# Another start-up order for a recommender tower: four small fields picked for tile 1, and slot 1's squares dealt into slot 0's chain

### What does this kernel compute?

```python
e = stack([tbl_f[ids[:, f]] for f in range(24)], axis=1)        # 2048 x 24 x 16
X = e
for W in (W0, W1, W2):                                          # 64 outputs each
    X = einsum('bfd,bhd,fho->bod', e, X, W.reshape(24, X.shape[1], 64))
    outs.append(X.sum(axis=2))
h = concatenate(outs + [dense_ctx], axis=1)
y = relu(relu(h @ W_top1 + b_top1) @ W_top2 + b_top2) @ W_top3
```

### What was edited?

`PICKS_OF` becomes (6, 4): tile 1 picks four fields and gathers 20. VectorE splits and copies tile 0 ahead of building `wide`, `rows_of` and `fold`. Tile 1's picks go to `acc[0]` in two halves, the first behind `turn(0)`, the second in slot 0's chain. `keep_warm` adds two matmuls with an unused result. Slot 1's pair sums, squares and layer 1 move from `slot_zero` into the chain of slot 0, and `turn(1)` moves behind the first two contractions of slot 1.

```diff
-PICKS_OF = (6, 2)
+PICKS_OF = (6, 4)
@@ ScalarE
-            copy_small(1)
-            place_small(1)
-            act.wait_ge(w0_folded, 1)
-            nc.scalar.activation(w0_pair[:, :], ring[1][:, 1, 0:H], copy, scale=0.5).then_inc(w0_paired, 1)
...
             square(0, 0, 0)
             square(0, 1, 1)
             square(0, 2, None)
+            square(1, 0, 0)
             copy_x1(0)
-            for h in range(HGS):
-                copy_x1w(h, ring[1] if h % 2 else pair)
-            for c in range(3):
-                square(1, c, None)
+            square(1, 1, 1)
+            copy_x1w(0, pair)
+            copy_x1w(1, ring[1])
+            square(1, 2, None)
+            copy_x1w(2, ring[1])
+            copy_x1w(3, pair)
+            copy_small(1)
+            act.wait_ge(w0_folded, 1)
+            nc.scalar.activation(w0_pair[:, :], acc[0][:, BLK // 2:BLK // 2 + H], copy, scale=0.5).then_inc(w0_paired, 1)
             copy_x1(1)
+            place_small(1)
             turn_emb(0)
@@ VectorE: the splits of tile 0 and its copies to x0p
             match_ids(1)
+            for half in range(2):
...
+            dve.wait_ge(turned, 1)
+            for r in range(4):
...
             for f in range(FGS):
                 nc.vector.tensor_copy(wide[:, f, :].rearrange("p (h f) -> p h f", f=FG),
...
-            for half in range(2):
...
-            dve.wait_ge(turned, 1)
-            for r in range(4):
@@ TensorE, slot_zero and slot_one
-                pe.wait_ge(x1w_spread, 3)
-                add_pairs(1, 0, None)
                 contract(0, 0)
-                pe.wait_ge(x1w_spread, 4)
-                spread_x0(1)
-                pe.wait_ge(squared, 4)
-                add_pairs(1, 1, None)
-                layer1(1, 0)
-                pe.wait_ge(squared, 5)
-                add_pairs(1, 2, None)
-                layer1(1, 1)
-                layer1(1, 2)
                 contract(0, 1)
-                contract(0, 2)
                 pe.wait_ge(multiplied, products_of(0))
                 spread_x0(2)
-                for s in range(3, 8):
+                for s in range(2, 8):
...
-                turn(1)
                 pe.wait_ge(x1_copied, 2)
                 contract(1, 0)
                 contract(1, 1)
                 pe.wait_ge(multiplied, products_of(2))
                 spread_x0(4)
+                turn(1)
                 contract(1, 2)
@@ TensorE, the start
+            def keep_warm(rows):
+
+                nc.tensor.matmul(acc[1][:, 0:rows * H], ident[:, :], w1[:, 0:rows, :].rearrange("p c o -> p (c o)"), start=True, stop=True)
...
-            pick_small(1)
-            turn_small(1)
-            pe.wait_ge(fold_done, 2)
-            nc.tensor.matmul(ring[1][:, 1, 0:H], fold[:, :], w0a[:, 2, :], start=True, stop=True).then_inc(w0_folded, 1)
             pe.wait_ge(weights_in, 16 * 11)
             pe.wait_ge(gathered_most, 16 * MOST)
             for k in range(2):
                 nc.tensor.matmul(acc[1][:, :], ident[:, :], w1[:, 0:8, :].rearrange("p c o -> p (c o)"), start=True, stop=True)
-            pe.wait_ge(small_done, 5)
+            pe.wait_ge(small_done, 4)
             turn(0)
+            pe.wait_ge(ids_matched, NS + PICKS_OF[1])
+            pick_two(1, 0)
+            keep_warm(4)
             pe.wait_ge(w0_copied, 1)
-            pe.wait_ge(w0_paired, 1)
-            pe.wait_ge(picks_done, FGS + 2 * HGS)
             pe.wait_ge(first_copied, 1)
             pe.wait_ge(turn_helped, 1)
             add_pairs(0, 0, 0)
             add_pairs(0, 1, 1)
+            keep_warm(4)
             pe.wait_ge(turn_copied, 1)
             pe.wait_ge(turn_helped, 2)
             add_pairs(0, 2, None)
+            pe.wait_ge(squared, 1)
+            add_pairs(1, 0, 0)
             for c in range(3):
                 layer1(0, c)
+            pe.wait_ge(squared, 4)
+            pe.wait_ge(picks_done, FGS)
             spread_x0(0)
+            add_pairs(1, 1, 1)
             pe.wait_ge(x1_copied, 1)
+            pe.wait_ge(picks_done, FGS + 2 * HGS)
             spread_x1(0, pair)
+            pe.wait_ge(squared, 5)
             spread_x1(1, ring[1])
+            pick_two(1, 2)
+            pe.wait_ge(fold_done, 2)
+            nc.tensor.matmul(acc[0][:, BLK // 2:BLK // 2 + H], fold[:, :], w0a[:, 2, :], start=True, stop=True).then_inc(w0_folded, 1)
             pe.wait_ge(x1w_spread, 1)
-            spread_x1(2, pair)
+            add_pairs(1, 2, None)
+            layer1(1, 0)
             pe.wait_ge(x1w_spread, 2)
-            spread_x1(3, ring[1])
+            spread_x1(2, ring[1])
+            pe.wait_ge(squared, 6)
+            spread_x1(3, pair)
+            pe.wait_ge(x1w_spread, 3)
+            spread_x0(1)
+            layer1(1, 1)
+            layer1(1, 2)
+            pe.wait_ge(x1w_spread, 4)
+            turn_small(1)
+            pe.wait_ge(w0_paired, 1)
             slot_zero()
```

More of the change, by code:

```diff
@@ L154, in tower @@
         half_turned = sem("half_turned")
+        first_weighed = sem("first_weighed")
         hi_half, lo_half, turn_half = sem("hi_half"), sem("lo_half"), sem("turn_half")
@@ L352, in split_hi @@
                 if t == 1:
-                    act.wait_ge(small_done, 5)
+                    act.wait_ge(small_done, 7)
                 act.wait_ge(turned, t)
@@ L372, in square @@
                 act.wait_ge(sums_ready, squares_of(p, c))
-                if c == 0 and p > 0:
+                if p == 1 and c < 2:
+                    act.wait_ge(first_weighed, c + 1)
+                elif p == 1:
+                    act.wait_ge(x1_ready, 1)
+                if c == 0 and p > 1:
                     act.wait_ge(x1_ready, p)
@@ L572, in copy_small @@
                 act.wait_ge(small_ready, 2 * t + 1)
-                nc.scalar.activation(small_t[:, 0, :], ring[1][:, 0, 0:TB], copy).then_inc(small_copied, 1)
+                nc.scalar.activation(small_t[:, 0, :], acc[0][:, 0:TB] if t else ring[1][:, 0, 0:TB], copy).then_inc(small_copied, 1)
                 if PICKS_OF[t] > 4:
@@ L791, in _ @@
             match_ids(1)
+            for half in range(2):
+                cols = slice(half * D // 2, (half + 1) * D // 2)
+                dve.wait_ge(hi_done if half else hi_half, 1)
+                nc.vector.tensor_tensor(parts[:, cols, F:2 * F], emb[:, 0].rearrange("p f d -> p d f")[:, cols],
+                                        parts[:, cols, 0:F].bitcast(F32), ALU.subtract).then_inc(lo_done if half else lo_half, 1)
+            dve.wait_ge(turned, 1)
+            for r in range(4):
+                for odd in range(2):
+                    rows = misc[1][64 * odd:64 * odd + TURNED].rearrange("p (j r g b) -> p r g j b", r=4, g=GC, b=CB)[:, r]
+                    cols = x0p[64 * (r % 2):64 * (r % 2) + TURNED, 0, r // 2, :]
+                    last = nc.vector.tensor_copy(cols.rearrange("p (g k j e b) -> p k e g j b", g=GC, k=2, e=2, b=CB)[:, 1, odd], rows)
+                if r % 2 == 1:
+                    last.then_inc(turn_helped, 1)
             for f in range(FGS):
@@ L885, in layer1 @@
                     m.then_inc(x1_ready, 1)
+                elif p == 0:
+                    m.then_inc(first_weighed, 1)
             def add_third_pairs(p, b):
@@ L1191, in spread_ids @@
             def spread_ids(t):
-                pe.wait_ge(ids_widened, 5 if t else 4)
+                pe.wait_ge(ids_widened, 7 if t else 4)
                 pe.wait_ge(ident_in, 16)
@@ L1197, in spread_ids, with picked_of, pick_two, pick_small @@
                 m.then_inc(ids_spread, 1)
[L1199 to L1213, removed]
+            def picked_of(t, i):
+                bank = acc[0] if t else ring[1][:, i // 4, :]
+                return bank[32 * (i % 4):32 * (i % 4) + 32, 0:TB]
+            def pick_two(t, first):
+                for c in range(HOTS[0]):
+                    for i in (first, first + 1):
+                        if c < HOTS[i]:
+                            m = nc.tensor.matmul(picked_of(t, i), tables[:, i, c * D:(c + 2) * D],
+                                                 hots_of(t, i)[:, c, :], start=c == 0, stop=c == HOTS[i] - 1)
+                if first >= 2:
+                    m.then_inc(small_ready, 1)
+            def pick_small():
+                pe.wait_ge(tables_in, 16 * NS)
+                for first in range(0, NS, 2):
+                    pe.wait_ge(ids_matched, first + 2)
+                    pick_two(0, first)
             def turn_small(t):
@@ L1224, in turn_small @@
                 m.then_inc(small_turned, 1)
+            def keep_warm(rows):
+                nc.tensor.matmul(acc[1][:, 0:rows * H], ident[:, :], w1[:, 0:rows, :].rearrange("p c o -> p (c o)"), start=True, stop=True)
             spread_ids(0)
-            pick_small(0)
+            pick_small()
             pe.wait_ge(sums_made, 1)
```

### Where does the old version spend its time?

How to read it: one execution, slowest core, us unless ns; L and a number is a source line. 1 busy time by engine, 2 the same in 40 slices (tenths; PEclk the granted TensorE clock), 3 DMA queues, 4 the chain that set the end, 5 groups by cost and what they waited for, 6 DMA issues and landing times.

```text
span 690.9 us, 12134 instructions
## 1 busy us (share of the span) xinstructions
PE 670.8 (97%) x4742; PEld 272.9 (39%) x4742; DVE 500.2 (72%) x515; ACT 304.7 (44%) x526; POOL 393.2 (57%) x462
## 2 busy tenths in 40 slices
PE   5799999999999999999999999999999999999997
PEld 5523333343334433343334333343334333343355
DVE  7657787968897494878887576678888568486950
ACT  0454354454446442544454442544444543433143
POOL 6777777777777777737776774727777111101000
PEclk9889999999999999999999999999999999999999
DMA  9307677765785757537675765537676664556700
GB/s 150 43 8 153 126 144 138 142 120 108 148 149 98 135 109 134 114 63 147 134 156 101 134 138 108 93 79 146 134 147 133 128 130 80 89 108 126 135 4 1
DMA packets 94610, 78.33 MB, mean 113 GB/s; under 512 B 53123, under 2 KB 62585, under 8 KB 94537
## 3 DMA queue, kind: packets, MB, share of 16 engines
q1 hardware_dynamic: 81741, 74.02, 55.2%
q0 software_dynamic: 12032, 3.10, 3.8%
q10 hardware_dynamic: 780, 0.43, 0.2%
HBM read 9.34 MB, written 3.15 MB: 18 GB/s over the span
## 4 chain that ended last, share of the span: by engine, by line
PE 87%; DVE 6%; SPq 2%; DMA 2%; ACT 1%; issue 1%; DVEq 0%; ACTq 0%
PE acc L913 45%; PE acc L882 8%; PE ring L860 5%; PE misc L932 4%; DVE prod L685 4%; PE misc L943 3%; PE ring L961 3%; PE ring L874 3%; PE misc L921 2%; SPq L265 2%; PE misc L851 2%; PE ring L1210 2%; DMA x1w<-x 2%; PE ring L952 2%; PE acc L904 2%; PE ring L953 1%
## 5 line engine op out<-in xcount | busy, mean ns | idle before, releaser
L685 DVE TENSOR_TENSOR prod<-ring,x1w 128x1024 f32<-128x1024 f32 x384 | 443.2, 1217 | 138.4 <-PE ring L860 120.4
L331 POOL DMA_INDIRECT emb<-in_table,idx x376 | 356.7, 949 | 149.2 <-issue 145.7
L913 PE MATMUL acc<-prod,w 128*64 128x512 f32 x1536 | 366.4, 602 | 0.4 <-DVE prod L685 0.2
L913 PEld LDWEIGHTS acc<-prod,w 128*64 128x64 f32 x1536 | 97.2, 136 | 189.8 <-issue 146.5
L377 ACT ACTIVATE squares<-ring 120x1024 f32<-120x1024 f32 (+1 forms) x75 | 76.7, 1025 | 173.2 <-PE ring L874 138.3
L882 PE MATMUL acc<-squares,w 120*64 120x512 f32 x288 | 76.4, 615 | 0.3 <-ACT squares L377 0.2
L431 ACT ACTIVATE gram<-misc 128x400 f32<-128x400 f32 x64 | 51.2, 904 | 38.0 <-PE misc L932 32.5
L313 POOL TENSOR_TENSOR halves<-x 128x256 f32<-128x256 f32 x20 | 15.2, 761 | 91.9 <-ACT x L390 47.1
L364 ACT ACTIVATE x0p<-misc 48x256 fp32r<-48x256 f32 x120 | 45.3, 378 | 9.6 <-PE misc L851 7.3
L860 PEld LDWEIGHTS ring<-x0p,wide 48*128 48x128 f32 x192 | 18.0, 184 | 78.0 <-issue 62.5
L860 PE MATMUL ring<-x0p,wide 48*128 48x512 f32 x192 | 48.1, 498 | 0.1
(11 more groups left out here) (120 smaller groups left out, 422.2 us busy)
## 6 DMA issues: line engine op xcount, KB each, us to landing
x1w<-x SPq DMA_DIRECT2D x248, 256.0 KB, 5.1
emb<-in_table,idx POOLq DMA_INDIRECT x376
x_rows<-emb_t SPq DMA_DIRECT2D x16, 192.0 KB
diag<-x_rows SPq DMA_DIRECT2D x128, 24.0 KB
w<-in_w SPq DMA_DIRECT2D x3, 384.0 KB
wt<-in_wt SPq DMA_DIRECT2D x1, 512.0 KB
wt1a<-in_wt SPq DMA_DIRECT2D x1, 256.0 KB
tables<-in_table ACTq DMA_DIRECT2D x3, 78.1 KB
```

What stands on the lines that cost most here:

```text
L331: nc.gpsimd.indirect_dma_start(out=emb[:, t % 2, f, :], out_offset=None, in_=x["tables"][f], in_offset=bass.IndirectOffsetOnAxis(ap=idx[:, ...
L685: nc.vector.tensor_tensor(prod[:, (STEPS * q + s) % NZ, :], ring[n % 2].rearrange("p k c -> p (k c)"), x1w[:, q % 2, h, :], ALU.mult).then ...
L913: m = nc.tensor.matmul(acc[q % 2][H * k:H * k + H, :], w1[:, h * FGS + f, :], z[:, k * BLK:(k + 1) * BLK], start=s == 0, stop=s == STEPS - 1)
```

### What were the times without the change?

| what | value |
|---|---|
| time, median of 3 (lowest to highest) | 694.84 us (694.47 to 694.96) |
| the profiled execution: its time, its span | 692.68 us, 690.9 us |
| TensorE busy | 670.8 us (97%) |
| TensorE busy between 110 and 650 us | 538.71 of 540.00 us |
| VectorE, ScalarE, GpSimd busy | 500.2, 304.7, 393.2 us |
| first contraction (slot 0) starts | 44.30 us |
| last stretch of slot 0's contractions ends | about 60.9 us |

### What did the forecast say?

TensorE was taken to bound the kernel, busy 538.71 of the 540 us after 110 us. A 1.5 us gain at the start less 1.0 us in slot 1 gave 0.5 us gained: 694.3 us, range 691.6 to 696.8.

### Faster or slower?

The edit cost 0.52% of the run time.

| what | before | after |
|---|---|---|
| median of 6 runs each | 694.65 us | 697.19 us (696.6 to 699.22) |
| ratio, 95% interval | | 1.0052 (1.0037 to 1.0067) |
| the profiled execution: its time, its span | 692.68 us, 690.9 us | 697.3 us, 695.5 us |
| TensorE busy | 670.8 us | 673.1 us |
| last layer-1 product of slot 0 ends | 38.67 us | about 38.1 us |

The change is slower by 0.52%. (The two medians alone stand at 1.0037, the lower end of the ratio's interval; the 21 runs of the kernel before that stand beside the experiments have a median of 693.3 us, 3.9 us under that of the change.) The table finds the place. In the two profiled executions the kernel is 0.6 us ahead when slot 0's layer 1 ends, 0.6 us behind when slot 0's contractions are done, 3.3 us behind at slot 2's first pair sum, and 4.7 us behind one spread later.

What follows compares the result with a forecast made beforehand.

Steps and rivals of the forecast that it cites:

- What bounds the kernel: Whole kernel: TensorE bounds it, busy 538.71 of the 540 us after 110 us; shifts in the first two slots shift the end.
- Layer 1 of slot 0 at full clock: Layer 1 of slot 0, three squares: 12 passes take about 2.6 us at full clock instead of 5.39 us at 0.50.
- The gain at the end of layer 1: End of slot 0's layer 1: the last product ends at 37.2 us instead of 38.7, a gain of 1.5 us.
- The first half of tile 1's picks: Behind tile 0's turn, ahead of the first pair sums: 20 picks cost 1.9 us of the 3.85 us that 40 took.
- The second picks: Two more fields of tile 1: about 18 picks, 1.4 us, partly where TensorE waited.
- Slot 1: the step that failed: Slot 1: turn(1) behind two contractions starts the 3.12 us copies later, slot 2's pair sums wait; 1.0 us worse against slot 0.
- The strongest way to slower: Start: TensorE idles from about 20 us; turn, picks, layer 1 at half clock, ending near 39.7 us; 696.8 us; slower 0.27.

### Why was the prediction wrong?

The forecast was 694.3 us, about even with a small gain; the change measured 697.19 us, 0.52% slower than before and outside the range of 691.6 to 696.8 us. The main cause is one line of the change: the turn of tile 1 moved from the head of slot 1 to behind two contractions and a spread. With that line alone put back, the kernel took 692.69 us, 0.15% faster than before; with that line alone moved in the old kernel, 698.29 us, 0.65% slower than before. In the profiled executions, 4.7 us are lost by the third spread of slot 1: 4.1 us in slot 1, 1.2 us in the longer chain from the end of slot 0's layer 1 to the end of slot 0, less 0.6 us gained ahead of it.

- **What bounds the kernel.** The forecast said that TensorE's stream is the bound, so that a shift in the first two slots reaches the end. That held: 4.7 us behind at 81.07 us, 4.6 us behind in the span.
- **Layer 1 of slot 0 at full clock.** The forecast was about 2.6 us for its 12 passes instead of 5.39 us. It measured 2.80 us, at a granted clock of 1.00.
- **The gain at the end of layer 1.** The forecast was an end at 37.2 us, 1.5 us sooner than before; it came at about 38.1 us, 0.6 us sooner. The granted clock was 0.50 from 24 to 30 us, behind a stretch in which TensorE waited 4.7 us for gathers, so the turn of tile 0 took 1.91 us instead of 1.12 us. The first half of tile 1's picks took 2.44 us where 1.9 us was put, and there the clock was not to blame (0.97): the forecast read the x40 of the old kernel's row as 40 picks, but each pick stands in the row as two matmuls (18 picks as x36), so those 3.85 us were the cost of 20 picks. And 0.6 us is no sure gain: three profiled executions with this same start ended that layer at 37.55, 38.10 and 39.22 us.
- **The second picks.** The forecast named 1.4 us for the 18 picks of two more fields, partly in waits, but its sum, 1.5 us gained less 1.0 us for slot 1, has no term for them. The group took 2.37 us. From the end of slot 0's layer 1 to the end of slot 0 the kernel took 23.47 us, against 22.28 us before; with the group cut to 2 of its 18 calls it took 21.54 us, from an end of layer 1 at the same 38.10 us. The mechanism was named, the size was too small, and it was left out of the sum.
- **Slot 1: the step that failed.** The forecast named the later copies of the turned tile and the emptier wait at slot 2's pair sums, and put the price at 1.0 us. It measured 4.10 us: from slot 0's end to the third spread of slot 1 the kernel before took 9.80 us, the change 13.90 us. The stretch from slot 0's end to slot 2's first pair sum grew from 4.29 to 6.94 us, by 2.65 us, of which TensorE waited 2.20 us for the copies. Only one contraction, 1.08 us long, stood between the turn and the first product that needs all 3.12 us of the copies, and the two contractions that used to run beside the copies had already run ahead of the turn.
- **The part that had no price.** Behind that wait the granted clock fell to 0.50, and 1.45 us more went: the stretch from the pair sum to the third spread took 6.96 us instead of 5.51 us. With unused matmuls put into the gaps, the turn still late, the stretch ahead of the pair sum kept its 6.94 us, and this part vanished: 5.51 us again, and 695.26 us in all. The Trainium skill, on the page "TensorE: Matmul & The Clock Gate", section "HAM oscillation — how this bites in real kernels", tells of matmul groups that start at half clock because a wait came before them. By that page, the trace agrees in part: 0.50 from 72 to 74 us, with the engine fully busy, but the first work behind the idle pieces, from 70.12 to 71 us, still ran at 1.00.
- **The strongest way to slower.** It was put at the start: the clock low through turn, picks and layer 1. The turn did run at 0.50, but the picks ran at 0.97 and layer 1 at 1.00, and that layer ended at 38.1 us and not at 39.7 us. The clock did cost time, but in slot 1, behind a wait that the change itself made. That this way's 696.8 us lies near the measured 697.19 us is chance.

What stood behind the wait in TensorE's program could not fill it. VectorE had the product of the next contraction done at about 67.5 us, yet that contraction ran at 72.44 us, since three pair sums stood in front of it. The Trainium skill says on the page "PSUM — Partial Sum Buffer", section "Engine vs sequencer instructions", that matmuls start and complete in program order. By that sentence, the trace agrees: nothing overtook the pair sum during its 2.20 us of waiting.

Two fewer gathers for tile 1 let ScalarE split that tile at 52.12 instead of 56.93 us. The gain went nowhere: VectorE's part of the split stands behind a fixed product in its program and ran at 58.45 us, against 57.82 us before.

What is left open: the rest of the change, with the turn first, is worth 0.15% (interval 0.03 to 0.27%). How that splits between the warmed start, the reordered squares and the picks was not tried, beyond the 1.9 us of the second picks. Nor do the profiles show where it is gained: with the turn first, the profiled execution ended slot 0 1.8 us later than that of the kernel before (62.71 instead of 60.95 us), and it was the slowest of its ten runs.

### What carries over to other kernels?

When an instruction moves later, find who waits for its result and what the engine has left to do meanwhile: the price is the chain that starts there (here turn, 3.12 us of copies, pair sum) less the work that still stands beside it. If TensorE will idle in that gap, add what its clock may lose afterwards (here 1.45 to 2.96 us); unused matmuls in the gap show, in one run, how much is wait and how much is clock, as long as they do not lengthen the gap. Before a row's time is divided by its count, check what the count holds: here one pick was two matmuls of the row. An input that arrives sooner is worth nothing while a fixed place in an in-order program holds its consumer.

### What did the runs show of the hardware?

The clock fell behind idle pieces none of which was longer than 2.2 us. In the change they were 2.20 us, a pair sum of 0.5 us, then 1.12 us, and the clock was still 1.00 from 70 to 71 us. In the old kernel with the late turn the pieces were the same, but the clock averaged 0.75 already from 68 to 70 us; with the picks cut, 0.52 (columns as in the microsecond table above):

```profile
66.00:68.00 2.00, 0.00 (x0) 1.00 0.26 29
68.00:70.00 2.00, 0.83 (x4) 0.75 0.36 42
```

```profile
66.00:68.00 2.00, 0.49 (x2) 1.00 0.40 45
68.00:70.00 2.00, 1.82 (x6) 0.52 0.20 25
```

In the kernel before, a lone wait of 1.12 us at the same place left the clock at 1.00. How long it stays low differs between kernels with the same wait: the stretch behind it lost 1.45 us at a mean of 0.75 in the change, 2.67 us at 0.58 in the old kernel with the late turn, and 2.96 us (8.47 less 5.51) at 0.60 with the picks cut. These are one profiled execution each, and why the length differs stays open.
